# Loading x and u in 16 KB runs on two queues, sorted by VectorE transposes, in a graph layer with dropout and layer norm

## The edit

x and u are read so that each partition gets 64 consecutive rows, one run of 16 KB, instead of runs of two rows, 512 B. Each of the two is loaded by four transfers, one for each quarter of the partitions (32 partitions, 512 KB): SyncE's queue loads quarters 0 and 1, ScalarE's queue quarters 2 and 3, u ahead of x on both. Both land in the third slot of the ring, and VectorE sorts each into the old order with two transposes of 32x32 blocks: u goes into the last quarter of `adj_t`, x into `x_sb`. The mask is computed from the sorted u; its pieces 2 to 7 follow behind the third transpose of chunk 0. The third slot is free for adj when x has been sorted. Of the four memsets of `adj_t` VectorE keeps two, GpSimd takes one, and the last is dropped, as u is written there.

```diff
-    x_k = x.rearrange("(c w p e) d -> c p w (e d)", w=CW, p=P, e=E)
-    u_k = u.rearrange("(c w p e) d -> c p w (e d)", w=CW, p=P, e=E)
+    x_rows = x.rearrange("(b a n) d -> a b (n d)", a=Q, b=B)
+    u_rows = u.rearrange("(b a n) d -> a b (n d)", a=Q, b=B)
...
-        u_in = adj_in[:, (RING - 1) * RH:(RING - 1) * RH + 2, :].rearrange("p n k -> p (n k)").rearrange("p (i f) -> p i f", f=PIECE)
+        u_in = adj_in[:, (RING - 1) * RH:(RING - 1) * RH + 2, :].rearrange("p n k -> p (n k)")
+        x_in = adj_in[:, (RING - 1) * RH + 2:RING * RH, :].rearrange("p n k -> p (n k)")
+        u_sb = adj_t[:, Q - 1, :]
...
-        def load_x(eng, i):
-            eng.dma_start(u_in[:, i, :].rearrange("p (w f) -> p w f", w=CW), u_k[i]).then_inc(x_loaded[i], 16)
-            eng.dma_start(x_sb[:, i, :].rearrange("p (w f) -> p w f", w=CW), x_k[i]).then_inc(x_loaded[i], 16)
+        def lanes(flat):
+            return flat.rearrange("p (b e d) -> p e d b", b=B, e=E)
+
+        def load_rows(eng, quadrants):
+            for a in quadrants:
+                eng.dma_start(u_in[a * B:(a + 1) * B], u_rows[a]).then_inc(u_loaded, 16)
+            for a in quadrants:
+                eng.dma_start(x_in[a * B:(a + 1) * B], x_rows[a]).then_inc(x_loaded, 16)
...
                 if m == RING - 1:
-                    sp.wait_ge(x_kept, PIECES)
+                    sp.wait_ge(x_turned, E)
...
-            for i in range(PIECES):
-                load_x(sp, i)
+            load_rows(sp, (0, 1))
...
         def _(act):
+            load_rows(act, (2, 3))
...
             def mark_kept(i):
-                dve.wait_ge(x_loaded[i], 32)
-                nc.vector.tensor_scalar(keep[:, i, :], u_in[:, i, :], P_DROP, None, ALU.is_ge, saturate=False).then_inc(x_kept, 1)
+                nc.vector.tensor_scalar(keep[:, i, :], u_sb[:, i * PIECE:(i + 1) * PIECE], P_DROP, None, ALU.is_ge, saturate=False).then_inc(x_kept, 1)
...
                 dve.wait_ge(quarter_used, n * Q + q + 1)
+                if n == 0 and q == Q - 1:
+                    dve.wait_ge(x_kept, PIECES)
...
                     if turn_no == 3:
+                        if n == 0:
+                            for s in range(STEPS, PIECES):
+                                mark_kept(s)
...
-            for q in range(Q):
+            for q in range(2):
                 nc.vector.memset(adj_t[:, q, :], 0.0).then_inc(turned[q], HALVES)
-            for i in range(PIECES):
+            dve.wait_ge(u_loaded, Q * 16)
+            for e in range(E):
+                nc.vector.transpose(lanes(u_sb)[:, e], lanes(u_in)[:, e]).then_inc(turned[Q - 1], 1)
+            dve.wait_ge(turned[Q - 1], E)
+            for i in range(STEPS):
                 mark_kept(i)
-            dve.wait_ge(x_kept, PIECES)
+            dve.wait_ge(x_loaded, Q * 16)
+            x_flat = x_sb[:, :, :].rearrange("p i f -> p (i f)")
+            for e in range(E):
+                nc.vector.transpose(lanes(x_flat)[:, e], lanes(x_in)[:, e]).then_inc(x_turned, 1)
...
             def drop(s):
-
+                pool.wait_ge(x_turned, E)
                 pool.wait_ge(x_kept, min(s, PIECES - 1) + 1)
...
                 nc.gpsimd.memset(x_rep[:, i, :, :], 0.0).then_inc(x_rep_by_pool[i], 1)
+            nc.gpsimd.memset(adj_t[:, 2, :], 0.0).then_inc(turned[2], HALVES)
```

More of the change, by code:

```diff
@@ L97, in build @@
         last_loaded = [[sem(f"last_loaded{j}_{i}") for i in range(HALVES)] for j in range(len(LAST_PIECES))]
-        x_loaded = [sem(f"x_loaded{i}") for i in range(PIECES)]
+        x_loaded = sem("x_loaded")
+        u_loaded = sem("u_loaded")
+        x_turned = sem("x_turned")
         x_kept = sem("x_kept")
```

## The program it belongs to

```python
# x: 8192 x 64, adj: 8192 x 8192, u: 8192 x 64, all float32
keep = (u >= 0.1).astype(x.dtype)
x_drop = x * keep / (1.0 - 0.1)
out = layernorm(x + jnp.matmul(adj, x_drop), axis=-1)   # eps 1e-5, no weights
```

## Where the time went without the edit

| | before |
|---|---|
| median of 3 runs | 682.84 us (681.95 to 685.68) |
| the profiled execution | 682.81 us, span 680.7 us |
| VectorE busy | 608.5 us, 89% of the span |
| TensorE matmul busy | 539.3 us, 79% |
| ScalarE, GpSimd busy | 412.6 us, 148.9 us |
| HBM read / written | 272.63 MB / 2.10 MB, 404 GB/s over the span |
| chain that ended last | loads of adj 67%, VectorE 16%, issue 9%, TensorE 5% |

### One profiled run, no edit

One profiled execution on the slowest core, in us unless ns is written; L12 is line 12 of the kernel. 1 busy time (PEld: TensorE's weight loads), 2 busy tenths in 40 slices (PEclk: granted clock), 3 DMA queues, 4 the chain that ended last, 5 costly groups with the idle time before them and its releaser, 6 DMA issues.

```text
span 680.7 us, 36274 instructions
## 1 busy us (share of the span) xinstructions
PE 539.3 (79%) x17028; PEld 430.0 (63%) x17028; DVE 608.5 (89%) x438; ACT 412.6 (61%) x673; POOL 148.9 (22%) x176
## 2 busy tenths in 40 slices
PE   6357688887779887787897967798777979779985
PEld 4246566775567766676675755687565767558774
DVE  7678888999889998899898998899988999889995
ACT  0707756655774855677556667656568574577860
POOL 2301111111411232111411114111231113211321
PEclk9869899887789988888987988998888997779999
DMA  9999999999999999999999999999999999999990
GB/s 261 417 423 423 421 421 421 422 421 423 423 421 421 422 422 423 423 422 421 421 423 423 422 421 420 424 423 422 420 412 421 423 422 421 420 364 411 401 368 28
DMA packets 50151, 274.99 MB, mean 404 GB/s; under 512 B 1616, under 2 KB 12880, under 8 KB 20432
## 3 DMA queue, kind: packets, MB, share of 16 engines
q1 hardware_dynamic: 49376, 273.03, 98.1%
q0 software_dynamic: 480, 1.57, 0.6%
q10 hardware_dynamic: 272, 0.13, 0.1%
HBM read 272.63 MB, written 2.10 MB: 404 GB/s over the span
## 4 chain that ended last, share of the span: by engine, by line
DMA 67%; DVE 16%; issue 9%; PE 5%; SPq 2%; DVEq 0%; ACT 0%; ACTq 0%
DMA adj_in<-adj 67%; DVE adj_t L283 15%; PE acc L380 5%; SPq L173 1%; SPq L172 1%; PE agg L404 0%; DVE stats L309 0%; DVEq L277 0%; DVE mean_var L314 0%; PE agg L409 0%; DVE x_sb L370 0%; SPq L198 0%; DVE x_sb L366 0%; DVE var_eps L319 0%; ACT sums L261 0%
## 5 line engine op out<-in xcount | busy, mean ns | idle before, releaser
L380 PE MATMUL acc<-adj_t,x_rep 32*64 32x256 f32 x16896 | 523.3, 406 | 135.0 <-DVE adj_t L283 122.3
L283 DVE STREAM_TRANSPOSE adj_t<-adj_in 128x2048 f32<-128x2048 f32 x248 | 550.6, 2281 | 60.3 <-DMA adj_in<-adj 46.7
L380 PEld LDWEIGHTS acc<-adj_t,x_rep 32*64 32x64 f32 x16896 | 414.4, 143 | 240.6 <-issue 163.8
L233 ACT ACTIVATE x_rep<-x_next 32x512 f32<-32x512 f32 (+1 forms) x640 | 402.0, 628 | 231.1 <-PE acc L380 220.4
L477 POOL COPY x_rep<-x_next 128x512 f32<-128x512 f32 x64 | 39.3, 614 | 334.6 <-PE acc L380 334.6
L469 POOL TENSOR_TENSOR x_next<-keep,x_sb 128x512 f32<-128x512 fp8e4 x64 | 70.7, 1106 | 170.2 <-ACT x_rep L233 152.4
L483 POOL TENSOR_TENSOR rstd<-var_eps,neg_half 128x4 f32<-128x4 f32 x16 | 16.2, 1018 | 20.6 <-DVE var_eps L319 20.6
L295 DVE STREAM_TRANSPOSE adj_t<-adj_in 128x2048 f32<-128x2048 f32 (+2 forms) x12 | 18.0, 1559 | 0.5 <-DMA adj_in<-adj 0.5
L342 DVE MEMSET adj_t<- 128x4096 f32 x4 | 13.9, 3472 | 4.2 <-issue 4.2
L404 PEld LDWEIGHTS agg<-fold,sums 128*128 128x128 f32 x128 | 14.9, 191 | 3.8 <-issue 2.7
L404 PE MATMUL agg<-fold,sums 128*128 128x64 f32 x128 | 16.0, 278 | 0.7 <-ACT sums L261 0.7
(11 more groups left out here) (17 smaller groups left out, 13.0 us busy)
## 6 DMA issues: line engine op xcount, KB each, us to landing
adj_in<-adj SPq DMA_DIRECT2D x58, 4096.0 KB, 16.9
adj_in<-adj SPq DMA_DIRECT2D x8, 2048.0 KB, 15.8
adj_in<-adj SPq DMA_DIRECT2D x6, 1024.0 KB, 14.5
adj_in<-u SPq DMA_DIRECT2D x8, 256.0 KB, 4.7
x_sb<-x SPq DMA_DIRECT2D x8, 256.0 KB, 5.3
adj_in<-adj SPq DMA_DIRECT2D x4, 512.0 KB, 11.9
out<-h POOLq DMA_DIRECT2D x6, 256.0 KB, 7.2
out<-h SPq DMA_DIRECT2D x1, 256.0 KB, 8.4
```

The source lines that it names most:

```text
L233: last = nc.scalar.activation(to, at, COPY)
L283: nc.vector.transpose(dst[:, i], src).then_inc(turned[q], 1)
L380: return nc.tensor.matmul(acc[r][half * D:(half + 1) * D, 0:COLS], x_rep[part, step, (kq - r) % Q, col:col + D], moving[part], start=start ...
```

## Expected

The prediction took the transfers to set the pace: x and u at 422 GB/s end 4.0 us earlier, less 0.5 us for queues out of step, VectorE's additions absorbed. So 682.8 - 3.5 = 679.3 us, range 677.6 to 683.0.

## Timing with the edit

Change in run time: +0.32%.

| | before | after |
|---|---|---|
| median | 684.61 us (681.95 to 687.32, 10 runs) | 685.91 us (685.44 to 687.53, 10 runs) |
| the profiled execution, its span | 682.81 us, 680.7 us | 685.53 us, 683.6 us |
| second half of adj landed (trace) | 38.9 us | 42.3 us |

Each time is the median of ten runs; the median ahead of the prediction was of three. The ratio after to before is 1.0032, with a 95% interval of 1.0017 to 1.0047. That is slower by about 2.2 us (the two medians in the table are 1.3 us apart), where 3.5 us less were predicted.

A forecast was written before the change was run, and what follows sets the result against it.

The forecast's parts named there:

- The transfers set the pace, and a shift of the adjacency stream reaches the end: Ring of adjacency slots, filled at 422 GB/s nearly all the time: its stream starts 3.5 us earlier, all reaching the end.
- x and u flow at the stream's 422 GB/s and end 4.0 us earlier: Loads ahead of the adjacency stream: need 9.9 us at 422 GB/s, ending at 12.3 us instead of near 16.3.
- less 0.5 us because the two queues need not stay in step: x and u loads: 0.5 us taken off the 4.0 us gain, as each queue writes a quarter of the partitions.
- Two queues write two quarters at a time: x and u loads: each queue writes a quarter of the partitions at a time; 0.5 us taken off the gain.
- The strongest way to the other side: x and u loads at 211 GB/s need 19.9 us, end 6 us later, kernel 688.8 us; chance of slower 0.10.
- The four transposes that sort u and x cost 2.3 us each: VectorE before the first adjacency data: about 2.3 us each, by the adjacency transposes of the same size.
- The six compares moved behind the third transpose of adj: VectorE, chunk 0: 0.6 us each, 3.7 us in all, moved into a gap of 3.9 us.
- The additions on VectorE are absorbed: VectorE: sorting falls before first adjacency data, where it idles 5.4 us; compares fit a 3.9 us gap; no time added.
- the 4.0 us that the sum gave as the ideal: x and u loads: end at 12.3 us instead of near 16.3, 4.0 us earlier, before 0.5 us is taken off.

## Review

### Why the prediction was wrong

The main cause of the measured outcome: a transfer into one quarter of the partitions moves bytes at about half of the 422 GB/s at which adj streams, and the second queue hardly helps. x and u went at 197 GB/s in the first 8 us and 236 in the next, where the 512 B runs had reached 210 and 299. The second half of adj landed 3.4 us later (42.3 us against 38.9), and the kernel took 0.32% more, about 2.2 us. With x and u written by one transfer each over all 128 partitions, the 16 KB runs and all of the sorting kept, they went at 410 to 442 GB/s, and the kernel took 678.69 us against 683.30 us of the kernel before, ratio 0.9924 (0.9901 to 0.9948). That kernel puts the rows in another order and so does not compute the reference; no run here has such a transfer with the rows in the right order.

Point by point:

- *The transfers set the pace, and a shift of the adjacency stream reaches the end.* Right in the main. With adj late by 3.4 us the span grew by 2.9 us; with the transfers over all partitions the next load was released 3.9 us earlier, and the time fell by 0.76%, 5.2 us (3.6 to 6.8). Single executions can differ from the shift by some 2 us: in the one profiled with the transfers over all partitions the lead was 3.8 us at 600 us and 1.6 us at the end, as its last 221 matmuls took 8.04 us at a granted clock of 0.79, against 6.36 us at 1.00 in the kernel before.
- *x and u flow at the stream's 422 GB/s and end 4.0 us earlier, less 0.5 us because the two queues need not stay in step.* This is the step that failed: they flowed at 236 GB/s (8 to 16 us), and instead of 3.5 us gained, adj came 3.4 us late. The forecast took the size of the runs to be all that held x and u back, and the quarters of the partitions for a detail. A 16 KB packet into a quarter took 1.1 us, and 0.61 us in a transfer over all partitions, so the quarters cost nearly twice the engines' time for the same bytes. With each quarter read contiguously from HBM the second half of adj landed at 42.6 us, against 42.3, so the spacing of the reads is not the cause. The Trainium skill, page "SBUF — State Buffer", section "Door 1: The DMA port swizzle (why `[64,N]` ≈ `[32,N]`)", says that partitions 0 to 63 reach 8 of the 16 ports of SBUF, as 0 to 31 do, and 64 to 127 the other 8. The traces agree: single transfers of 64 partitions, 0 to 63 and 64 to 127, went at 213 to 221 GB/s, and one over 32 to 95, which takes 32 partitions from each of these sets, went at 442.
- *Two queues write two quarters at a time.* They do, but the engines take the queues in turns: 16 packets of one, then 16 of the other. That these turns are why two quarters on different halves do not reach the full rate fits that order, and was not tested apart. With everything on one queue adj landed at 44.4 us, with two queues at 42.3 us; with the two quarters that were in flight together taken from the same half of the partitions (0 with 1) it was 44.5 us, as with one queue. So two queues on different halves save 2 us out of some 20, and a 16 KB packet took 1.1 us there, against 1.27 us in the other two. The page "SBUF — State Buffer" of the Trainium skill, section "Can I just issue two DMAs to hit both halves?", answers no, with +6% measured for two concurrent transfers, one on each half, over a single one. Here the gain was about 10%, larger than that and likewise far from twice the rate.
- *The strongest way to the other side: half the stream's rate, 6 us later, 688.8 us.* The mechanism was this one. Its size was too large, since two queues on different halves moved 236 GB/s, not 211: the delay was 3.4 us. With the quarters on one queue it came to 5.5 us (44.4 against 38.9), close to the 6. What was wrong was to give slower only one chance in ten.
- *The four transposes that sort u and x cost 2.3 us each.* Mis-sized: 4.2 us each, 16.8 us for the four. They read and write with a stride of 512 B, where the adjacency transposes write 32 elements side by side; that the stride is the reason was not tested. The six compares moved behind the third transpose of adj took 3.0 us, against 3.7 forecast.
- *The additions on VectorE are absorbed.* Right in the outcome: with the same sorting at the same price, but the loads at the full rate, the kernel was faster than before by 5.2 us (3.6 to 6.8), and the 4.0 us that the sum gave as the ideal lie within that. The place was not the one forecast. The sorting was to fall before the first adjacency data; in that kernel VectorE went from it into adj with no wait and was the last to finish at the start. What absorbed it was the load behind: released at 39.5 us, it took 14.9 us, 5 us longer than its bytes need.

### What to carry to other kernels

When a load is reshaped, look at both ends of it: a longer run on the HBM side gained nothing here where the transfer spanned partitions of one half only (0 to 63 or 64 to 127). Span both halves within a single transfer, as two transfers on two queues did not add up to it here. And when a forecast names a mechanism of full size against it that no row of the profile rules out, its chance is not small.

### What the runs showed of the hardware

- Transfers into 32 partitions, into 0 to 63, and into 64 to 127 all took x and u at 201 to 246 GB/s (windows of 4 us from 4 to 16 us); 32 to 95, and all 128, at 410 to 442.
- Of two queues, each writing a different half, the DMA engines served 16 packets in turn; the gain over one queue was 2 us in 4.2 MB (packets of 1.11 us against 1.27).
- The DMA share of a window stayed near 1.0 at 236 GB/s as at 422: the packets of 16 KB took 1.1 us instead of 0.61, so the share counts slow packets as busy time and does not tell a slow transfer from a full one. The GB/s column does.
- A 32x32-block transpose of 128x2048 float32 took 4.2 us with both sides at a stride of 512 B, and 2.28 us in the form used for adj; that the stride makes the difference was not tested.
- The same 221 matmuls took 6.36 us at a granted clock of 1.00 and 8.04 us at 0.79.
